# Attention with equal pieces of values per window, early fetches in GpSimd's queue, and the second tile's maxima beside the first tile's scores

**Profile.** One profiled execution on the slowest core, in us unless ns is written; L12 is line 12 of the kernel. 1 busy time (PEld: TensorE's weight loads), 2 busy tenths in 40 slices (PEclk: granted clock), 3 DMA queues, 4 the chain that ended last, 5 costly groups with the idle time before them and its releaser, 6 DMA issues. The chain is left out here.

```text
span 2464.2 us, 52869 instructions
## 1 busy us (share of the span) xinstructions
PE 2360.1 (96%) x20187; PEld 1488.6 (60%) x20187; DVE 1944.3 (79%) x3721; ACT 1490.5 (60%) x2907; POOL 229.4 (9%) x204
## 2 busy tenths in 40 slices
PE   7998999999999999999999999996898999999997
PEld 4564444444454555544444455555787888888886
DVE  6678999999999898999999998955744666665664
ACT  2225667787777777777777777772233454554553
POOL 1000000000000000000001000001111233332332
PEclk9968999999999999999999999998899999999998
DMA  7973000004000005000001000002243454444534
GB/s 255 310 187 62 13 10 10 5 7 80 10 10 11 12 17 112 19 11 10 10 2 40 4 4 4 4 6 90 68 139 112 122 136 107 110 133 131 137 93 122
DMA packets 143170, 167.91 MB, mean 68 GB/s; under 512 B 54552, under 2 KB 108312, under 8 KB 142888
## 3 DMA queue, kind: packets, MB, share of 16 engines
q1 hardware_dynamic: 130008, 144.83, 19.5%
q0 software_dynamic: 12832, 20.29, 4.7%
q10 hardware_dynamic: 128, 0.03, 0.0%
HBM read 117.86 MB, written 48.56 MB: 68 GB/s over the span
## 5 line engine op out<-in xcount | busy, mean ns | idle before, releaser
L932 DVE TENSOR_REDUCE a_mp<-a_pm 128x1 f32<-128x512 f32 (+3 forms) x2176 | 1302.2, 666 | 85.3 <-PE a_pm L1097 43.2
L1059 ACT ACTIVATE a_p<-a_ps 128x512 f32<-128x512 f32 (+2 forms) x2176 | 1108.8, 591 | 384.2 <-PE a_ps L1178 299.3
L1097 PE MATMUL a_pm<-a_k,a_q 48*128 48x512 f32 (+3 forms) x2304 | 830.5, 439 | 5.5 <-ACT p_xs L371 1.8
L1178 PE MATMUL a_ps<-a_q,a_k 50*128 50x512 f32 (+3 forms) x2304 | 792.3, 435 | 13.2 <-ACT a_p L1059 6.5
L1178 PEld LDWEIGHTS a_ps<-a_q,a_k 50*128 50x128 f32 x2304 | 380.1, 187 | 426.8 <-ACT a_p L1059 365.2
L1200 PE MATMUL a_po<-a_p,a_v 128*32 128x128 f32 (+2 forms) x8536 | 609.2, 388 | 0.9
L1097 PEld LDWEIGHTS a_pm<-a_k,a_q 48*128 48x128 f32 x2304 | 391.3, 188 | 56.9 <-DVE a_mp L932 38.6
L1200 PEld LDWEIGHTS a_po<-a_p,a_v 128*32 128x32 f32 x8536 | 191.9, 109 | 191.2 <-issue 126.0
L1626 DVE TENSOR_TENSOR e_hf<-e_g,e_pu 128x512 f32<-128x512 f32 x128 | 88.2, 689 | 172.0 <-ACT e_g L1581 166.7
L1581 ACT ACTIVATE e_g<-e_pg 128x512 f32<-128x512 f32 x128 | 76.6, 599 | 242.4 <-PE e_pu L1659 242.4
L1669 PE MATMUL e_po<-e_wdp,e_hp 128*128 128x256 f32 x1536 | 203.2, 284 | 0.0
(11 more groups left out here) (163 smaller groups left out, 1679.3 us busy)
## 6 DMA issues: line engine op xcount, KB each, us to landing
e_wgu<-in_wg SPq DMA_DIRECT2D x18, 1024.0 KB, 5.6
e_wgu<-in_wu SPq DMA_DIRECT2D x18, 1024.0 KB, 7.7
e_wd<-in_wd SPq DMA_DIRECT2D x18, 1024.0 KB, 10.2
a_q<-q_parts SPq DMA_DIRECT2D x192, 64.0 KB, 2.4
q_parts<-p_parts SPq DMA_DIRECT2D x16, 512.0 KB, 4.4
k_parts<-p_parts SPq DMA_DIRECT2D x16, 512.0 KB, 5.0
a_k<-k_parts SPq DMA_DIRECT2D x64, 128.0 KB, 3.5
v_padded<-p_v SPq DMA_DIRECT2D x8, 544.0 KB, 5.3
```

Of the source, the lines that this page charges most:

```text
L932: eng.tensor_reduce(mp[:, i, heads[0]:heads[-1] + 1, r, kc], ps[:, 0:len(heads) * w].rearrange("p (a n) -> p a n", n=w), AX.X, ALU.max).th ...
L1059: eng.activation(pr[:, i, heads[0]:heads[-1] + 1, off:GT], pS[n % HEADS][:, 0:len(heads) * w].rearrange("p (a n) -> p a n", n=w), ACT.Exp) ...
L1097: last = eng.matmul(ps[:, n * w:(n + 1) * w], QT[t % SLOTS][tile, a, r * P:(r + 1) * P], KT[g % 2][tile, a, kc * GT:kc * GT + w], start=n ...
L1178: last = eng.matmul(ps[:, m * w:(m + 1) * w], KT[TILES[t][0] % 2][tile, a, b * P:(b + 1) * P], QT[t % SLOTS][tile, a, off:GT], start=m == ...
```

**Timings so far.**

| what | value |
|---|---|
| time, median of 3 | 2465.17 us (2460.47 to 2467.17) |
| the profiled execution | 2465.87 us, span 2464.2 us |
| PE busy | 2360.1 us, 96% |
| DVE busy | 1944.3 us, 79% |
| ACT busy | 1490.5 us, 60% |
| POOL busy | 229.4 us, 9% |
| granted TensorE clock over the span | 0.978 |
| DMA busy, tenths, first five slices of 61.6 us | 7 9 7 3 0 |
| DVE busy, tenths, the same slices | 6 6 7 8 9 |

**Reference program.**

```python
def attention(xn):
    Q, K, V = heads(xn @ W_Q), heads(xn @ W_K), heads(xn @ W_V)   # 16 heads of 16
    scores = einsum('bhqd,bhkd->bhqk', Q, K) / 4 + causal
    probs = softmax(scores)
    return einsum('bhqk,bhkd->bhqd', probs, V) @ W_o

def ffn(xn):
    scores = softmax(xn @ gate_w.T).T
    weight, idx = top_k(scores, 512)                 # per expert
    g, u = xn[idx] @ Wg[e].T, xn[idx] @ Wu[e].T
    out = scatter_add(gelu(g) * u @ Wd[e].T * weight)
    return out + gelu(xn @ Sg.T) * (xn @ Su.T) @ Sd.T

out = x + attention(layernorm(x)) + ffn(layernorm(x))
```

**Modification.** The values get 128 more columns in a window only when more than 768 columns are ready, where before it was when more than one block was. Tile 1 (the second) starts two windows later than it could (PAUSE), and its 17 leftover uses move from the stretch before the stream into the windows of tile 0; LATE and its filler matmuls go. GpSimd's queue issues the fetches of queries, keys and values for groups 0 and 1 and the rows of ones, with semaphores of their own, where SyncE's queue did. ScalarE loads the exponential's table right behind the projection, and stores the maxima of tile 0 only; SyncE's queue stores those of tile 1, behind the fetches for n = 3.

```diff
--- before.py
+++ after.py
@@ -49,6 +49,7 @@
 HALF = P // 2
 TW = D + E
 HIGH, LOW = 0, 1
+EARLY = 2
 NEG = -1e30
 EPS = 1e-5
 
@@ -143,6 +144,7 @@
         self.V = k.sb("a_v0", [P, NT, HG * VD + VW - VD])
         self.s_kv = [k.sem(f"a_kv0{n}") for n in range(NG)]
         self.s_q = [k.sem(f"a_sq{n}") for n in range(3)]
+        self.s_eq, self.s_ekv = ([k.sem(f"p_{n}{i}") for i in range(EARLY)] for n in ("eq", "ekv"))
         self.s_one, self.s_pad, self.s_ones = k.sem("a_one"), k.sem("a_pad"), k.sem("p_ones")
         self.s_tab, self.s_xst, self.s_vst, self.s_pst = (
             [k.sem(f"p_{n}{s}") for s in range(2)] for n in ("tab", "xst", "vst", "pst"))
@@ -178,8 +180,15 @@
     def ahead(self, eng, n):
         eng.wait_ge(self.s_pst[n % 2], 64 * (n // 2 + 1) + 64)
         eng.wait_ge(self.s_vst[n % 2], 16 * (n // 2 + 1) + 16)
-        self.queries(eng, self.QT[n], self.s_q[n], 0, n)
-        self.keys(eng, self.KT, self.V, self.s_kv[n], 0, n)
+        self.queries(eng, self.QT[n], (self.s_eq if n < EARLY else self.s_q)[n], 0, n)
+        self.keys(eng, self.KT, self.V, (self.s_ekv if n < EARLY else self.s_kv)[n], 0, n)
+
+    def keys_in(self, eng, sems, g, n):
+        early = g % 2 == 0 and n < EARLY
+        if early and g == 0:
+            eng.wait_ge(self.s_ekv[n], self.KV)
+        else:
+            eng.wait_ge(sems[g % 2][n], self.KV * (g // 2 + (0 if early else 1)))
 
     def stored(self, eng):
         for s in range(2):
@@ -265,15 +274,14 @@
                     group(i, s, True, True)
             for n in range(NG - 4, NG):
                 group(n // 2, n % 2, n + 3 < NG, n + 2 < NG)
-                if n == NG - 4:
-                    eng.wait_ge(front.s_ones, 16)
-                    front.ones(eng, front.KT, front.s_one)
-                if n < NG - 2:
-                    front.ahead(eng, n - (NG - 4))
 
         def gpsimd(eng):
             eng.dma_start(k.ones.rearrange("r (p n) -> (r p) n", n=P), k.onesf[0:2 * T // P, :]).then_inc(front.s_ones, 16)
             eng.memset(front.V[:, :, HG * VD:], 0.0).then_inc(front.s_pad, 1)
+            eng.wait_ge(front.s_ones, 16)
+            front.ones(eng, front.KT, front.s_one)
+            for n in range(EARLY):
+                front.ahead(eng, n)
 
         def vector(eng, beside):
             ch = Chain(eng, s_dve)
@@ -675,9 +683,11 @@
         SLOT_STEPS = [0, 3, 4, 6]
 
         SPAN = 5
+        SIZES = [3, 3, 3, 3, 4, 3, 3, 3]
+        HELD = sum(SIZES)
         BITS = 32
         CHUNK = 3 * P
-        LAG = 2
+        LAG, BACKLOG, PAUSE = 2, 6 * P, 2
 
         def columns(t, r, kc):
             return GT if kc < TILES[t][1] else (r + 1) * P
@@ -713,17 +723,21 @@
             for blk in range(ALL):
                 both = 2 * (GT - skipped(blk)) <= GT
                 todo.append([("score", blk, heads, i) for heads in ([(0, 1)] if both else [(0,), (1,)]) for i in range(2)])
-            out, issued, blk, pv, col = [], {}, 0, 0, skipped(0)
+            out, issued, blk, pv, col, pause = [], {}, 0, 0, skipped(0), PAUSE
             while pv < ALL:
                 items, pieces, room = [], [], CHUNK
                 while blk < ALL and len(items) < HEADS and (blk < pv + PBUF):
+                    if blk == START[1] and pause:
+                        break
                     items.append((blk, len(todo[blk]) - 1))
                     todo[blk].pop()
                     if not todo[blk]:
                         issued[blk] = len(out)
                         blk += 1
+                if blk == START[1] and not items:
+                    pause -= 1
                 ready = [b for b in range(pv, blk) if issued.get(b, len(out)) + LAG <= len(out) or blk == ALL]
-                if len(ready) > 1:
+                if sum(GT - (col if b == pv else skipped(b)) for b in ready) > BACKLOG:
                     room += P
                 while pv in ready and room > 0:
                     end = min(GT, col + max(room, P) // P * P)
@@ -763,9 +777,9 @@
             length = [100 + sum(60 + GT - skipped(blk) for blk, _ in items) / 2 + sum(2 * (y - x) for _, x, y in pieces)
                       for items, pieces in WINDOWS]
             at = [sum(length[:w]) for w in range(n + 1)]
-            due = [BEGIN[t] - SPAN for t in range(LAST + 1)]
-            first = [u for t in range(LAST + 1) if due[t] <= 0 for u in UNITS[t] + [("max", t)]]
-            rest = [u for t in range(LAST + 1) if due[t] > 0 for u in UNITS[t] + [("max", t)]]
+            due = [BEGIN[t] - (SPAN if t > 1 else PAUSE) for t in range(LAST + 1)]
+            rest = [u for t in range(LAST + 1) for u in UNITS[t] + [("max", t)]]
+            first, rest = rest[:HELD], rest[HELD:]
             goals = []
             for t in range(LAST + 1):
                 if due[t] > 0:
@@ -795,10 +809,7 @@
             return first, lists
 
         FIRST, LISTS = plan()
-        HEAD = len([u for u in FIRST if u[0] == "max"])
-        SIZES = [3, 3, 3, 3, 4, 3, 3, 3]
         BESIDE = {(NG - 2 + n // 4, n % 4): FIRST[sum(SIZES[:n]):sum(SIZES[:n + 1])] for n in range(8)}
-        LATE = FIRST[sum(SIZES):]
         SOFT = BEGIN[2 * NQ - 1]
 
         def stream():
@@ -871,6 +882,8 @@
                 for n in range(3, SLOTS):
                     fetch_q(n)
                     fetch_kv(eng, 0, n)
+                    if n == 3:
+                        store_max(eng, 1)
                 front.ones(eng, KT[1], s_one1)
                 for n in range(NQ):
                     fetch_kv(eng, 1, n)
@@ -887,7 +900,7 @@
                         if SLOTS <= t and w == BEGIN[t - SLOTS + 1] + 1:
                             eng.wait_ge(s_st, SCORED[START[t - SLOTS + 1] - 1])
                             fetch_q(t)
-                        if IN.get(("max", t)) == w - 1:
+                        if t > 1 and IN.get(("max", t)) == w - 1:
                             store_max(eng, t)
                         if IN.get(("out", t)) == w - 1:
                             store_rows(t)
@@ -900,13 +913,13 @@
                 for t in range(2):
                     eng.wait_ge(s_as[t], 16 * (LAST + 1) // 2)
                 for t in range(LAST + 1 - SLOTS, LAST + 1):
-                    eng.wait_ge(s_q[t % SLOTS], QS * (t // SLOTS + 1))
+                    eng.wait_ge(s_q[t % SLOTS], QS * (t // SLOTS + (0 if t % SLOTS < EARLY else 1)))
                     eng.wait_ge(s_nq[t % SLOTS], MS * (t // SLOTS + 1))
                 eng.wait_ge(s_one1, 32)
                 eng.wait_ge(soft.s_dq, 16)
                 for p in range(2):
                     for n in range(NQ):
-                        eng.wait_ge(s_kv[p][n], KV * NHG // 2)
+                        eng.wait_ge(s_kv[p][n], KV * (NHG // 2 - (1 if p == 0 and n < EARLY else 0)))
 
             @block.gpsimd
             def _(eng):
@@ -916,7 +929,7 @@
                 eng.memset(V[1][:, :, HG * VD:], 0.0).then_inc(s_pad, 1)
                 for n, w in enumerate(shared):
                     eng.dma_start(k.shared[n], w).then_inc(s_shd, 16)
-                eng.wait_ge(s_ws, 16 * len(shared))
+                eng.wait_ge(s_ws, 16 * len(shared) + 1)
                 for n in range(len(shared)):
                     eng.tensor_copy(k.WSH[n][:, :, 0, :], k.WSH[n][:, :, 1, :].bitcast(F32)).then_inc(s_wh, 1)
                     eng.wait_ge(s_wh, n + 1)
@@ -1033,8 +1046,6 @@
                         work(u)
 
                 project_vector(eng, beside)
-                for u in LATE:
-                    work(u)
                 for w, row in enumerate(STREAM):
                     if w == SOFT:
                         soft.shift(eng)
@@ -1065,8 +1076,9 @@
                     eng.copy(OT[t % 2][:, :], pO[:, :]).then_inc(s_ev, 1)
 
                 project_scalar(eng)
-                for t in range(HEAD):
-                    store_max(eng, t)
+                eng.activation(OT[0][:, 0:1], k.onesf[:, 0:1], ACT.Exp).then_inc(s_ws, 1)
+                eng.wait_ge(s_ws, 1)
+                store_max(eng, 0)
                 front.stored(eng)
                 for w, row in enumerate(STREAM):
                     if w == SOFT + 3:
@@ -1084,12 +1096,15 @@
                     _, t, heads, r, kc, i = u
                     g, j = TILES[t]
                     if g < 2 and kc not in seen[t]:
-                        eng.wait_ge(s_kv[g % 2][kc], KV * (g // 2 + 1))
+                        front.keys_in(eng, s_kv, g, kc)
                     if g > 1 and t % NQ == 0 and not seen[t]:
                         for n in range(NQ):
-                            eng.wait_ge(s_kv[g % 2][n], KV * (g // 2 + 1))
+                            front.keys_in(eng, s_kv, g, n)
                     if not seen[t]:
-                        eng.wait_ge(s_q[t % SLOTS], QS * (t // SLOTS + 1))
+                        if t < EARLY:
+                            eng.wait_ge(front.s_eq[t], QS)
+                        else:
```

(7 more changed lines are left out.)

**Predicted.** In the middle VectorE was taken to bind; in the opening, SyncE's list of fetches ahead of the third tile's stored maxima. Sum: 2465 - 5 (opening) - 23 (middle) = 2437 us, range 2405 to 2462.

**Outcome.** Change in run time: -0.96%.

| | before | after |
|---|---|---|
| median of 15 runs, us | 2468.82 | 2443.06 |
| ratio (95% interval) | | 0.9904 (0.9881 to 0.9926) |
| span of the profiled execution, us | 2464.2 | 2438.2 |

The changed kernel is 1.0% faster. The sum of the prediction (2437 us) was close, yet it holds by luck, by two errors that cancel: the opening lost about 12 us where 5 were forecast as gained, and the middle gained 39.6 us where 23 were forecast.

The account below looks back on a forecast made before the run.

Parts of the forecast that it names:

- Middle: Long middle of attention: equal 384-column pieces free time until VectorE binds; 6 to 8 us per 400, call it 23.
- VectorE is what binds in the end: Middle, 384 columns everywhere: TensorE would need 1.69 us, VectorE 1.8 with three maxima of about 0.60 us.
- The two rows from which the forecast read the pace: Middle: a 0.43 us value stretch takes 1.98 us to the next, one with 384 columns (0.85) takes 1.69.
- the 23 us: Middle: gain over 1,400 us, taken from 21 to 28, at 6 to 8 us per 400.
- VectorE's 34 idle us: Middle, 600 to 1000 us: the most VectorE time that smoothing could free in 400 us.
- Opening: Opening of attention: scores start at about 130 us, a lead up to 20 us; 5 us gain counted.
- 4 to 7 us: Opening: part of the lead of up to 20 us that is kept; 5 in the sum.
- one early fetch, 7 us: Opening, SyncE's list behind the projection: one early fetch leaves it, about 7 us by estimate, its queries alone 4.25.
- the second tile's store by its issuing alone, 2.9 us: Opening, SyncE's list: the second tile's store joins it, four issues taking 2.9 us.
- The other side: Opening and middle: fetches in the full projection and exponentials waiting lose 5 and 15 us, giving 2485; slower 0.08.
- Its first half: Opening: two fetches in GpSimd's queue fall into the projection, whose DMA engines are full already; 5 us lost.

**Why the prediction was right, and where its terms were wrong.**

The forecast was 2437 us and faster by over 0.3%; measured were 2443.06 us against 2468.82, ratio 0.9904. **The cause of the gain is the new rule for the values, which cuts them into equal pieces of 384 columns.** With that rule alone on the kernel before, the kernel took 2429.98 us, ratio 0.9858 (0.9818 to 0.9899); with all the rest of the change but the old rule it took 2482.51 us, ratio 1.0052 (1.0032 to 1.0073).

**Middle: right in kind, size too small, and its reason shown in part.** The forecast said that a stretch with little of the values is paced by ScalarE and one with much leaves ScalarE idle, so that equal pieces free time until VectorE binds. From 600 to 800 us before, the next group of values started 1.84 us behind one of 128 columns, 1.89 behind one of 384 and 2.11 behind one of 512: short ones gave nothing back for what long ones cost. Between 260 and 1660 us TensorE's weight loads for scores waited 349.9 us for exponentials and ScalarE 261.9 us for scores; after it was 302.6 and 213.2. When the backlog that calls for more columns was set to 512 in place of 768, the pieces were uneven again, the waits were 351.3 and 256.1, and the time 2478.39 us. Two things came together with the equal sizes and no run parts them: each piece lies further behind its scores (8.42 scores on average, before 7.70), and the maxima are spread evenly over the windows. That VectorE is what binds in the end was not tested either. The two rows from which the forecast read the pace, 1.98 us behind a short group and 1.69 behind one of 384 columns, are not typical: one cycle later it is 1.75 and 1.90, and with 384 columns everywhere it came to 1.95.

The mis-sized term is the 23 us, which took a sixth to a quarter of VectorE's 34 idle us in each 400. VectorE's busy time between 600 and 1000 us did rise by just 7.0 us (365.93 to 372.93), and between 1000 and 1400 by 9.6 (373.43 to 383.02), but the tiles moved up by more: those that close at 581.96 and 1006.10 us before lie 11.5 us closer together after. What VectorE had idle was not the measure of what the stretch could give. From the close of the third tile to that of the last the gain was 39.6 us of 1416.0, 2.8%, where 23 of 1400 were 1.6%.

**Opening: sign wrong.** The forecast saw that SyncE's list of fetches sets when the third tile can start and kept "4 to 7 us" of the earlier start. The step that failed is the arithmetic on that list, in both its terms. It took off one early fetch, 7 us, but none leaves: before, both early fetches had been issued within the projection, and the one read for it, at 129.79 us, is the third tile's, which both kernels have there. The list only began 3.4 us earlier (126.35; in the other runs with this opening 126.20 to 128.79). And it added the second tile's store by its issuing alone, 2.9 us. The queue issues in order, and a store in the middle of it also makes it wait until its data are there: 9.0 us, from 140.42 to 149.46. So 3.4 us off and 11.9 on: the third tile's maxima were stored at 206.46 us in place of 199.10, TensorE waited 13.70 us for them in place of 6.21, and the third tile closed 12.5 us later. With that store moved to ScalarE's queue, idle at that time, the list took 69.2 us up to the third tile's store, as before (69.3), against 80.1 in the changed kernel, and the third tile closed at 250.54 us, 12.0 earlier than in the changed kernel and level with the kernel before (250.10): even then nothing was left of the 14.5 us by which the first tile closed earlier.

**What ate that lead** is told by the traces, not by an experiment. Part of it was only moved: 17 pieces of work on the second tile's maxima, which before came ahead of the first scores, now lie beside them, and with the store on ScalarE's queue the second tile closed 44.5 us behind the first, where before it was 33.9. The clock is the other candidate. TensorE idled for 9.71 us before the first tile's scores, waiting for its stored maxima, where the kernel before had filler matmuls and work of maxima to do; then its clock was at half:

```profile
120.00:140.00 20.00, 10.29 (x64) 6.80 (x64) 10.38 (x18) 5.40 (x9) 2.46 (x5) 0.71 0.75 244
140.00:160.00 20.00, 19.61 (x121) 11.26 (x116) 17.75 (x32) 5.07 (x11) 0.00 (x0) 0.50 0.34 79
160.00:180.00 20.00, 19.75 (x116) 12.60 (x116) 17.23 (x34) 7.38 (x14) 0.00 (x0) 0.50 0.53 144
180.00:200.00 20.00, 16.72 (x112) 9.33 (x109) 10.97 (x17) 6.72 (x13) 0.00 (x0) 0.50 1.14 172
200.00:220.00 20.00, 9.58 (x68) 5.10 (x70) 6.30 (x10) 4.32 (x9) 0.00 (x0) 0.50 0.45 93
220.00:260.00 40.00, 38.88 (x371) 20.96 (x371) 36.52 (x65) 25.00 (x50) 0.00 (x0) 0.91 0.06 15
```

These are stretches of the changed kernel; the columns are the stretch, its length, busy time of PE, PEld, DVE, ACT and POOL, the granted clock, DMA share and GB/s. The clock stands at 0.50 from 140 to 220 us, where the kernel before had 0.69, 0.50, 0.76 and 0.77 in the same four stretches. Two runs with uneven pieces give a price: where the mean clock from 220 to 260 us was 0.70 and not 0.89, the third tile took 8.7 us longer from its stored maxima to its close. That the slower clock took the rest of the lead fits this, but no run held it up with fillers, so its share stays open.

**The other side** of the forecast named a larger backlog that makes exponentials wait for the five probability buffers. It did not come: no exponential is listed as waiting for a value matmul from 262 to 1640 us, and ScalarE's busy time in the 400 us from 600 rose from 303.50 to 315.58. Its first half, a loss in the opening, did come, by another way: the projection was not slowed (SyncE's first queries behind it went out at 126.35 us, before at 129.79).

**What to carry to other kernels.**

When one in-order stream feeds two engines with few buffers between them, cut the filler work into equal pieces: an average that fits is not enough. Here a short piece gave nothing back (1.84 us to the next, against 1.89) and a long one cost 0.22 us more. Look then at what else the new plan moved (here the distance between producer and consumer, and the maxima of each window) before calling the sizes alone the cause. When something that must wait is moved into a queue of transfers, count its wait and not only its issue, for all that stands behind it, and count from the timeline what stands in the queue before and after; put it where the engine is idle anyway. An early start is worth nothing until the next thing that the work waits for also comes earlier.

**What the hardware showed that was not expected.**

- In the changed kernel the granted clock of TensorE fell to 0.50, that is 1.2 GHz, near 128 us, while the engine stood idle, and came back only near 227. In between it idled once more (13.70 us up to 210.42), but before that it counted as busy for 19.61 and 19.75 of 20 us in two stretches at 0.50. The kernel before stayed at 0.50 from 148 to 188 us, and counted as busy throughout from 156 to 188. The Trainium skill (TensorE: Matmul & The Clock Gate, "Part 1: The HAM clock gate") says that the throttled clock is the default and activity releases it. The fall agrees with that: it came while TensorE waited 9.71 us for the first tile's maxima. The missing return in two stretches of 98% busy time does not, so busy time as a profile counts it is no sure sign that the clock will come back.
- The clock can also fall without a long wait ahead of it. In the profiled execution with the second tile's store on ScalarE's queue it went from 1.00 to 0.50 near 1560 us, behind 5 us with TensorE busy for 4.29:

```profile
1555.00:1560.00 5.00, 4.29 (x44) 2.13 (x40) 4.83 (x14) 3.72 (x8) 0.00 (x0) 1.00 0.00 0
1560.00:1565.00 5.00, 5.00 (x34) 3.05 (x33) 4.22 (x14) 1.79 (x3) 0.00 (x0) 0.50 0.01 3
...
1590.00:1595.00 5.00, 5.00 (x39) 2.85 (x40) 2.02 (x5) 2.38 (x5) 0.00 (x0) 0.58 0.01 3
```

  It stayed there for about 30 us. Against the kernel before, that execution was 37.8 us ahead at the close of tile 27 and 24.0 at that of tile 31, the last: one such fall cost about 14 us. No matmul of TensorE waited longer than 0.7 us between 1535 and 1562, so what brought it on stays open.
